# A post-norm transformer tower on eight cores: an early transfer for the first mixing product, a softmax normalised by halves, and a reordered attention

## The chip, the cores and the metric

The kernel runs on the eight cores of one Trainium2 chip, cores 0 to 3 on one die and 4 to 7 on the other. Each core computes eight of the 64 batches by itself; nothing is exchanged between cores. The metric is the device time of the slowest core, in microseconds (us). Engines are named as in the profile: PE is TensorE's matmul, PEld its weight load, DVE is VectorE, ACT is ScalarE, POOL is GpSimd, SP is SyncE, whose queue issues most transfers.

## What is computed

```python
# x: [64, 64, 75, 3] (batch, time, node, channel)
for (A, W, b, m, v, g, be), relu in three layers:      # 3 -> 128 -> 128 -> 64 channels
    x = einsum('btvc,co->btvo', x, W)
    x = einsum('uv,btvo->btuo', A, x) + b              # the 75 nodes are mixed by A
    x = (x - m) * (g * rsqrt(v + EPS)) + be
    x = relu(x)                                        # not in the last layer
h = x.mean(axis=2)                                     # 64 tokens of 64 values per batch
h = layernorm(h + attention0(h))                       # one head
h = layernorm(h + gated_experts(h))                    # 64 experts, the top 6 by a softmax; own layernorm inside
h = layernorm(h + attention1(h))                       # 16 query heads, 1 key/value head, rotary, RMS norm, causal
h = layernorm(h + moe(h))                              # 8 experts of 128, the top 2, exact gelu
```

## The kernel before, in words

Every engine has its own instruction stream, written out by hand in `build`; semaphores join them. An engine runs its stream strictly in the written order, so an instruction that waits holds up all that is behind it on its engine.

**Head.** SyncE issues the transfers: the columns `cols`, the first tokens `x_t` (`load_x(0)`), the mixing table `mix`, the constants A, W1, W2, the rest of the tokens, then all weights. ScalarE issues the identity and the two halves of the first layer's weights. POOL copies the tokens into 32-row blocks (`copy_x`, L501). TensorE starts with constant matmuls on a tile of ones (`keep_busy`, L707; they write a scratch part of a bank and are read by nobody), then a diagonal matmul (L866) that spreads the gain of layer 0, then `y_product(0)` (L714): tokens times the mixing matrix, the first 75 by 75 part of `mix`. ScalarE and VectorE split y into a high and a low part (L1298, L1585), VectorE scales the weights of layer 0 (L1569; into the tile `p_sc`, from `pT`), ScalarE rounds them (L1377), VectorE forms the low part (L1576). Then layer 0 (L723), the matmul of A (L877), ReLU on ScalarE (L1276), and the loop over 44 units of mixing (`node_mix`, L736 and L738) and layer 1 (L749 to L752).

**Tokens.** The loop over units runs from there to about 188 us. The first chunk of 256 tokens passes the first attention beside it.

**Lattice, twice 16 steps.** `spread` (L913) copies the gate weights over the channels, VectorE multiplies them with the tokens (`weighted`, L1835, into four buffers `lat_z` and `prod`), `lattice` (L921) contracts with the experts. The second chunk's first attention is woven into the first loop by `beside_first(i)` on TensorE and on VectorE; the first chunk's queries and keys into the second loop by `beside_second(i)`. Chunk 1's `att_norm(1)` (L1638) feeds `gate_T(1)` (L800). Between the loops stands a block of constant matmuls ahead of `gate_weights_T(1)`.

**Second attention, four blocks of 128 tokens.** `queries` (L967, L969), their norms (`query_norms`, L982, with an output of two columns), ACT's squares (L1402), DVE's rotary product (`rope`, L1882), POOL's rotary sum (`rope_add`, L633). `scores(n, h)` (L1003, L1007) gives eight heads of block n, `scores_max` (L1888) their maximum, `exp_bias` (POOL, L640) the bias, `softmax_exp` (ACT, L1446) eight exponentials. `softmax_sum(n)` (DVE, L1898 and L1901) sums all 16 heads and takes the reciprocal once both halves of e are ready; `softmax_divide(n)` (POOL, L646) divides the block; `weights_T(n)` (L1019) transposes it, `copy_pT` (L1456) copies it, `values_out(n)` (L1030) multiplies it with the values. Constant matmuls stand between these where TensorE has nothing to do. `fold` (L829) is 16 matmuls of one column. `take_out(c)` (L1905) takes a chunk out, `rotary_norm` and `moe_norm` (L1638) normalise it, each with a root on POOL (`root`, L587 and L589).

**Experts.** `moe_rows_T` (L1040), `router` (L1049), hidden layers, second layers, and DVE's `add_expert` (L1971).

## Time and profile before

| | us |
|---|---|
| median of three runs | 308.81 (307.71 to 308.85) |
| the profiled execution | 308.27 |
| span of its slowest core (core 4) | 306.5 |
| spans of the eight cores | 302.7 to 306.5 |
| TensorE busy on core 4 | 292.5 (95%) |
| VectorE busy | 223.9 (73%) |
| ScalarE busy | 180.5 (59%) |
| GpSimd busy | 148.2 (48%) |

The span of a core is the time from its first to its last instruction. TensorE's share counts the constant matmuls as work, so it doesn't say how much of the time TensorE is needed; the timelines around a waiting instruction do. The granted clock is the share of TensorE's full clock of 2.4 GHz that the chip let through: 1.00 or 0.50 over a short stretch, a mean of the two over a longer one.

### The profile page before, as it was taken

The numbers are of one execution on the slowest core, as the hardware profiler recorded it, in microseconds if no ns is written. First come the engines' busy times: TensorE is split into PE (matmuls) and PEld (weight loads), VectorE is DVE, ScalarE is ACT, GpSimd is POOL, SyncE is SP. The second block draws the span as 40 slices with busy tenths as digits, with TensorE's granted clock in tenths as the row PEclk, the third lists the DMA queues.
The fourth block names the chain that finished last, engine by engine and source line by source line (L and its number), as shares of the span: only waits on it lengthen the run. The fifth ranks groups of instructions, "written<-read, shape, count | busy, mean of one in ns | idle before, by whom it ended". The sixth has DMA issues, their size and how long they took to land.

```text
span 306.5 us, 6249 instructions; the slowest of 8 cores (302.7 to 306.5 us)
## 1 busy us (share of the span) xinstructions
PE 292.5 (95%) x2305; PEld 243.8 (80%) x2309; DVE 223.9 (73%) x526; ACT 180.5 (59%) x401; POOL 148.2 (48%) x216
## 2 busy tenths in 40 slices
PE   6899999999999999999999999999899999999992
PEld 4799999999989899798998988447466767678772
DVE  3647597988888888565686787778886378657785
ACT  1476768677766767685768675202132387595450
POOL 3016586767567666546455555011171229515311
PEclk9999999999999999999999999999999599999997
DMA  7980000000000000000000000000000000000000
GB/s 133 301 291 20 4 0 1 2 0 2 0 0 3 0 3 0 0 2 0 2 1 3 0 1 2 0 2 0 2 0 2 2 2 0 2 2 2 0 3 17
DMA packets 4139, 6.21 MB, mean 20 GB/s; under 512 B 1642, under 2 KB 2880, under 8 KB 3854
## 3 DMA queue, kind: packets, MB, share of 16 engines
q1 hardware_dynamic: 3678, 5.24, 6.0%
q10 hardware_dynamic: 432, 0.59, 0.9%
q8 instruction: 18, 0.29, 0.4%
q14 instruction: 11, 0.09, 0.1%
HBM read 5.69 MB, written 0.13 MB: 19 GB/s over the span
## 4 chain that ended last, share of the span: by engine, by line
PE 77%; DVE 12%; ACT 4%; issue 3%; DMA 2%; SPq 0%; POOLq 0%; POOL 0%; DVEq 0%; ACTq 0%
PE bank L736 13%; PE bank L738 12%; PE bank L723 6%; PE bank L752 5%; PE bank L921 5%; PE bank L750 5%; PE bank L749 5%; PE bank L1007 3%; PE bank L992 3%; PE bank L707 2%; PE bank L714 2%; PE bank L913 2%; DMA mix<-in_mix_dram 2%; DVE res L1971 2%; PE bank L967 1%
## 5 line engine op out<-in xcount | busy, mean ns | idle before, releaser
L1592 DVE TENSOR_TENSOR ah_l<-bank,ah_h 128x450 fp32r<-128x450 f32 (+1 forms) x88 | 53.7, 610 | 38.1 <-ACT ah_h L1283 37.0
L518 POOL TENSOR_TENSOR prod<-prod,abar 128x450 f32<-128x450 f32 (+1 forms) x44 | 45.7, 1039 | 67.3 <-ACT prod L1291 67.3
L736 PE MATMUL bank<-mix,h_sb 128*128 128x150 f32 x336 | 71.6, 294 | 0.6 <-ACT h_sb L1276 0.6
L1283 ACT ACTIVATE ah_h<-bank 128x450 fp32r<-128x450 f32 (+1 forms) x88 | 47.0, 534 | 42.0 <-PE bank L738 40.3
L738 PE MATMUL bank<-mix,h_sb 97*128 97x150 f32 x336 | 70.4, 290 | 0.0
L736 PEld LDWEIGHTS bank<-mix,h_sb 128*128 128x128 f32 x336 | 56.9, 189 | 5.6 <-ACT h_sb L1276 0.9
L738 PEld LDWEIGHTS bank<-mix,h_sb 97*128 97x128 f32 x336 | 53.4, 190 | 0.0
L1276 ACT ACTIVATE h_sb<-bank 128x512 f32<-128x512 f32 (+1 forms) x86 | 50.7, 595 | 1.8
L526 POOL TENSOR_TENSOR prod<-prod 128x444 f32<-128x444 f32 x41 | 40.2, 979 | 5.9
L723 PE MATMUL bank<-w_hl,y_hl 128*128 128x512 f32 (+1 forms) x86 | 38.0, 446 | 0.5 <-DVE w_hl L1576 0.5
L749 PE MATMUL bank<-ah_h,w_h 128*128 128x450 f32 (+1 forms) x88 | 36.2, 412 | 0.0
L752 PE MATMUL bank<-ah_l,w_h 128*128 128x450 f32 (+1 forms) x88 | 32.7, 372 | 0.8 <-DVE ah_l L1592 0.8
L750 PE MATMUL bank<-ah_h,w_l 128*128 128x450 f32 (+1 forms) x88 | 32.0, 364 | 0.0
L1603 DVE SCALAR_TENSOR_TENSOR prod<-bank,neg_b,abar 128x450 f32<-128x450 f32 (+1 forms) x44 | 29.2, 663 | 0.2
L1291 ACT ACTIVATE prod<-bank,bn_bias 128x450 f32<-128x450 f32 (+1 forms) x44 | 27.2, 618 | 1.7 <-DVE sT L1616 1.4
L1616 DVE TENSOR_REDUCE sT<-prod 128x12 f32<-128x456 f32 (+2 forms) x44 | 27.3, 621 | 0.0
L707 PE MATMUL bank<-ones 128*128 128x256 bf16 x171 | 24.9, 295 | 1.2 <-POOL ones L479 1.2
L1446 ACT ACTIVATE p_sc<-bank,p_neg,q_rms 128x64 f32<-128x64 f32 x64 | 19.7, 439 | 4.0 <-POOL p_neg L640 3.9
L707 PEld LDWEIGHTS bank<-ones 128*128 128x128 bf16 x171 | 17.4, 105 | 5.4 <-issue 1.4
L752 PEld LDWEIGHTS bank<-ah_l,w_h 128*128 128x128 f32 x88 | 16.5, 188 | 4.1 <-DVE ah_l L1592 2.8
L633 POOL TENSOR_TENSOR qr<-rope_cs 128x256 f32<-128x256 f32 x16 | 11.4, 730 | 14.7 <-DVE rope_cs L1882 14.7
L750 PEld LDWEIGHTS bank<-ah_h,w_l 128*128 128x128 f32 x88 | 16.6, 189 | 1.8
(256 smaller groups left out, 493.0 us busy)
## 6 DMA issues: line engine op xcount, KB each, us to landing
lat_w<-in_lat_w_dram SPq DMA_DIRECT2D x1, 1024.0 KB, 8.5
vw<-in_q_w_dram SPq DMA_DIRECT2D x1, 1024.0 KB, 8.4
rows<-in_rows_dram SPq DMA_DIRECT2D x1, 516.0 KB, 7.6
pT<-in_w_blocks_dram ACTq DMA_DIRECT2D x2, 256.0 KB, 5.1
vw<-in_e_w_dram SPq DMA_DIRECT2D x1, 512.0 KB, 9.3
x_t<-in_x_dram SPq DMA_DIRECT2D x1, 281.2 KB, 7.6
p_sc<-in_mask_dram SPq DMA_DIRECT2D x1, 256.0 KB, 8.6
e_w<-in_e_w_dram SPq DMA_DIRECT2D x1, 256.0 KB, 9.2
```

The costliest lines, as they stand in the source:

```text
L518: ins = tt(nodes, nodes, abar[:].unsqueeze(1).to_broadcast([CH, width // V, V]), ALU.mult)
L526: tt(both[:, :, :, 0:FOLD], both[:, :, :, 0:FOLD], both[:, :, :, V - FOLD:V], ALU.add).then_inc(folded, 1)
L707: mm(ps[:, IDLE_AT:IDLE_AT + 2 * P], ones_bf[:, 0:P], ones_bf, start=start, stop=True, skip_group_check=True)
L723: mm(h0_ps[part][0:rows_n, :], y_hl[:, g % 2, at:at + rows_n], w0_hl[:, (k % 2) * HALF * CH:(k % 2 + 1) * HALF * CH], start=True, stop=Tru ...
L736: mm(ah_ps[pair][:, at:at + 2 * V], h0_sb[:, u % 2, 0, chans], mix[:, 0], start=(q == 0), stop=False, skip_group_check=True)
L738: ins = mm(ah_ps[pair][:, at + V:at + TV], h0_sb[0:REST, u % 2, 1, chans], mix[0:REST, 1], start=False, stop=True, skip_group_check=True)
L749: mm(out, w1_h[:], high, start=True, stop=False)
L750: mm(out, w1_l[:], high, start=False, stop=False)
L752: mm(out, w1_h[:], low, start=False, stop=True).then_inc(z_done, 1)
L1276: go(h0_sb[0:rows_n, u % 2, part, :], h0_ps[part][0:rows_n, :], ACT.Relu).then_inc(h0_ready, 1)
L1283: go(ah_h[:, pair, 0:width], ah_ps[pair][:, 0:width], ACT.Copy).then_inc(ah_high, 1)
L1592: tt(ah_l[:, pair, 0:width], ah_ps[pair][:, 0:width], ah_h[:, pair, 0:width].bitcast(F32), ALU.subtract).then_inc(ah_ready, 1)
```

## The change

The part of the mixing table that `y_product(0)` reads gets a transfer of its own, `mix_first`, into a part of `h0_sb` that is not yet in use. It is issued between `cols` and the first tokens. TensorE waits for it instead of for `mix`, and for `mix` only ahead of the matmul of A. The constant matmuls around the first y product go from 22 and 16 to 14, 6 and 14. `softmax_sum` and `softmax_divide` work on eight heads at a time, and `weights_T` waits for each half apart. In the attention and the lattice loops the written order changes on TensorE, VectorE and POOL, and the numbers of constant matmuls with it; in the expert stage one second-layer matmul group is moved ahead of hidden layers in two places, and one constant matmul goes. Lines of the changed kernel are 7 to 14 further down.

```diff
+        mix_first = h0_sb[0:V, 1, 0, 0:V]
...
             sp.dma_start(cols[:], t["cols"]).then_inc(cols_in, 16)
+            sp.dma_start(mix_first, t["mix"][0:V, 0, 0:V]).then_inc(first_in, 16)
             load_x(0)
...
-            def softmax_divide(n):
-                pool.wait_ge(inv_ready, n + 1)
-                probs = p_sc[:, n % 2].rearrange("p (h s) -> p h s", s=SEQ)
-                tt(probs, probs, p_inv[:, n % 2].unsqueeze(2).to_broadcast([P, HEADS, SEQ]), ALU.mult).then_inc(p_ready, 1)
+            def softmax_divide(n, h):
+                pool.wait_ge(inv_ready, 2 * n + h + 1)
+                probs = head_rows(n, h)
+                tt(probs, probs, p_inv[:, n % 2, some_heads(h)].unsqueeze(2).to_broadcast([P, HEADS // 2, SEQ]),
+                   ALU.mult).then_inc(p_ready, 1)
...
-            keep_busy(z_ps[1], 22, True)
+            keep_busy(z_ps[1], 14, True)
             pe.wait_ge(diag_ready, 1)
             mm(mix_ps[:, 0:CH], ones[:], diag[:, 0], start=True, stop=True).then_inc(rows_done, 1)
-            pe.wait_ge(mix_in, 16)
+            pe.wait_ge(first_in, 16)
             y_product(0)
+            keep_busy(z_ps[1], 6)
             pe.wait_ge(diag_ready, 2)
             mm(z_ps[0][:, 0:P], ones[:], diag[:, 1], start=True, stop=True).then_inc(rows_done, 1)
-            keep_busy(z_ps[1], 16)
+            keep_busy(z_ps[1], 14)
...
+            pe.wait_ge(mix_in, 16)
             pe.wait_ge(consts_in, CONSTS_IN)
...
             def weights_T(n):
-                pe.wait_ge(p_ready, n + 1)
                 for half in range(2):
+                    pe.wait_ge(p_ready, 2 * n + half + 1)
                     pe.wait_ge(vw_ready, min(n + 1, BLOCKS - 1) * 2 + half + 1)
...
                 if i == 1:
-                    keep_busy(lat_ps[0], 1)
                     tokens_T(1)
...
-            keep_busy(lat_ps[1], 32)
+            keep_busy(lat_ps[1], 30)
...
-            def softmax_sum(n):
-                dve.wait_ge(e_ready, 2 * n + 2)
-                order(vec.tensor_reduce(p_sum[:, n % 2], p_sc[:, n % 2].rearrange("p (h s) -> p h s", s=SEQ), AX_X, ALU.add))
-                order.wait()
-                wait_if(dve, p_ready, n - 1)
-                vec.reciprocal(p_inv[:, n % 2], p_sum[:, n % 2]).then_inc(inv_ready, 1)
+            def softmax_sum(n, h):
+                dve.wait_ge(e_ready, 2 * n + h + 1)
+                order(vec.tensor_reduce(p_sum[:, n % 2, some_heads(h)], head_rows(n, h), AX_X, ALU.add))
+                order.wait()
+                wait_if(dve, p_ready, 2 * (n - 2) + h + 1)
+                vec.reciprocal(p_inv[:, n % 2, some_heads(h)], p_sum[:, n % 2, some_heads(h)]).then_inc(inv_ready, 1)
...
-                if i == 12:
+                if i == 13:
                     att_norm(1)
...
             scores_max(3, 1)
+            copy_values(3)
+            softmax_sum(3, 0)
             take_out(0)
-            copy_values(3)
-            softmax_sum(3)
+            softmax_sum(3, 1)
             rotary_norm(0)
```

The order at the three places that matter most follows. TensorE's first rows, before: the constant matmuls on ones, the diagonal, y, and layer 0 (L723).

```order
L707 MATMUL bank<-ones 128x256 x22
L866 MATMUL bank<-diag,ones 128x128
L714 MATMUL bank<-mix,x_rep 128x75 x3
L870 MATMUL bank<-diag,ones 128x128
L707 MATMUL bank<-ones 128x256 x16
L723 MATMUL bank<-w_hl,y_hl 128x512
```

TensorE's first rows, after.

```order
L719 MATMUL bank<-ones 128x256 x14
L878 MATMUL bank<-diag,ones 128x128
L726 MATMUL bank<-h_sb,x_rep 128x75 x3
L719 MATMUL bank<-ones 128x256 x6
L883 MATMUL bank<-diag,ones 128x128
L719 MATMUL bank<-ones 128x256 x14
L735 MATMUL bank<-w_hl,y_hl 128x512
```

Eight constant matmuls fewer stand ahead of y, which reads the table from `h_sb`, and four more behind it.

POOL's queue around the last two blocks' divisions (L646, `p_sc`) and the first root of chunk 0 behind the attention (L587, L589), before.

```order
L646 TENSOR_TENSOR p_sc<-p_sc,p_inv 128x1024
L640 TENSOR_TENSOR p_neg<-p_max,q_neg 128x8 x4
L646 TENSOR_TENSOR p_sc<-p_sc,p_inv 128x1024
L587 TENSOR_SCALAR ln_var<-ln_mv 128x2
L589 TENSOR_TENSOR ln_rstd<-ln_var,half_neg 128x2
L646 TENSOR_TENSOR p_sc<-p_sc,p_inv 128x1024
```

The same piece of POOL's queue, after.

```order
L653 TENSOR_TENSOR p_sc<-p_sc,p_inv 128x512 x2
L647 TENSOR_TENSOR p_neg<-p_max,q_neg 128x8 x4
L653 TENSOR_TENSOR p_sc<-p_sc,p_inv 128x512 x2
L594 TENSOR_SCALAR ln_var<-ln_mv 128x2
L596 TENSOR_TENSOR ln_rstd<-ln_var,half_neg 128x2
L653 TENSOR_TENSOR p_sc<-p_sc,p_inv 128x512 x2
```

Each division is two now, in the same places; the root still stands ahead of the last block's division.

VectorE's queue from the last maximum to the rotary norm (`x_rot`), before: take_out (L1905 to L1627), the copies of the values (L1894), the sum and its reciprocal (L1898, L1901).

```order
L1888 TENSOR_REDUCE p_max<-bank 128x8
L1905 TENSOR_TENSOR res<-bank,x_lat 128x128
L1624 BN_STATS ln_stat<-res 128x6 x2
L1627 BN_AGGR ln_mv<-ln_stat 128x2 x2
L1894 COPY vw<-bank 128x512 x2
L1898 TENSOR_REDUCE p_sum<-p_sc 128x16
L1901 RECIPROCAL p_inv<-p_sum 128x16
L1638 TENSOR_SCALAR x_rot<-res,ln_mv,ln_rstd 128x64 x2
```

The same piece of VectorE's queue, after.

```order
L1898 TENSOR_REDUCE p_max<-bank 128x8
L1904 COPY vw<-bank 128x512 x2
L1908 TENSOR_REDUCE p_sum<-p_sc 128x8
L1911 RECIPROCAL p_inv<-p_sum 128x8
L1915 TENSOR_TENSOR res<-bank,x_lat 128x128
L1634 BN_STATS ln_stat<-res 128x6 x2
L1637 BN_AGGR ln_mv<-ln_stat 128x2 x2
L1908 TENSOR_REDUCE p_sum<-p_sc 128x8
L1911 RECIPROCAL p_inv<-p_sum 128x8
L1648 TENSOR_SCALAR x_rot<-res,ln_mv,ln_rstd 128x64 x2
```

take_out has moved behind the copies and the first half sum. On TensorE `moe_rows_T(0)` has moved ahead of `values_out(3)`.

## Rows read from the trace of the kernel before

**Rows 1.** Head line of the page: span of the slowest core.

```profile
span 306.5 us, 6249 instructions; the slowest of 8 cores (302.7 to 306.5 us)
```

**Rows 2.** Cores view: span and mean granted clock.

```profile
core 3: 304.9 us, clock 0.987
core 4: 306.5 us, clock 0.984
core 5: 305.5 us, clock 0.987
core 6: 302.7 us, clock 0.998
```

**Rows 3.** Timeline of core 6, head: start, us, engine, line [idle before <-releaser].

```profile
3.86 0.63 POOL L501 COPY x_rep<-x_t 75x144 f32<-75x144 f32 x2
...
6.54 0.89 PE L714 MATMUL bank<-mix,x_rep 75*128 75x75 f32 x6 [0.84 <-DMA mix<-in_mix_dram]
7.54 1.91 PE L707 MATMUL bank<-ones 128*128 128x256 bf16 x16
...
12.34 0.52 PE L736 MATMUL bank<-mix,h_sb 128*128 128x150 f32 x2 [0.57 <-ACT h_sb L1276]
...
8.04 0.93 DVE L1585 SCALAR_TENSOR_TENSOR y_hl<-bank,cols,y_hl 64x225 fp32r<-64x225 f32 x2 [1.16 <-ACT y_hl L1298]
```

**Rows 4.** Timeline of core 5, TensorE, head.

```profile
8.12 1.56 PE L714 MATMUL bank<-mix,x_rep 75*128 75x75 f32 x6 [2.81 <-DMA mix<-in_mix_dram]
...
9.98 3.62 PE L707 MATMUL bank<-ones 128*128 128x256 bf16 x16
...
15.25 0.48 PE L736 MATMUL bank<-mix,h_sb 128*128 128x150 f32 x2
```

**Rows 5.** Timeline of core 3, head: POOL, VectorE, TensorE.

```profile
5.54 0.55 POOL L501 COPY x_rep<-x_t 75x144 f32<-75x144 f32 x2 [1.45 <-DMA x_t<-in_x_dram]
...
7.50 0.69 DVE L1569 TENSOR_TENSOR p_sc<-pT,gain 128x512 f32<-128x512 f32 x1 [0.52 <-DMA pT<-in_w_blocks_dram]
...
14.51 0.42 PE L736 MATMUL bank<-mix,h_sb 128*128 128x150 f32 x2
```

**Rows 6.** Core 4: timeline, then a stretch (busy by engine, PEclk, DMA share, GB/s).

```profile
13.38 0.52 PE L736 MATMUL bank<-mix,h_sb 128*128 128x150 f32 x2 [0.58 <-ACT h_sb L1276]
...
240.00:242.00 2.00, 2.00 (x25) 1.98 (x24) 0.26 (x1) 0.00 (x0) 0.00 (x0) 0.50 0.00 0
```

**Rows 7.** Core 4: an issue on SyncE's queue; size and us to landing of a transfer.

```profile
1.16 0.46 SPq L452 DMA_DIRECT2D x_t<-in_x_dram  x1
...
mix<-in_mix_dram SPq DMA_DIRECT2D x1, 150.0 KB, 5.9
```

**Rows 8.** Timeline of core 6, first lattice loop: VectorE, TensorE.

```profile
204.84 0.60 DVE L1638 TENSOR_SCALAR x_att<-res,ln_mv,ln_rstd 128x128 f32<-128x128 f32 x2
205.36 0.68 DVE L1835 TENSOR_TENSOR lat_z<-bank,lat_x 128x512 f32<-128x512 f32 x1
...
205.66 0.38 PE L800 MATMUL bank<-ident,x_att 128*128 128x128 f32 x2
```

**Rows 9.** Timeline of core 6, second attention: POOL, VectorE, TensorE.

```profile
258.43 1.40 POOL L633 TENSOR_TENSOR qr<-rope_cs 128x256 f32<-128x256 f32 x2 [1.22 <-DVE rope_cs L1882]
...
275.16 1.90 POOL L646 TENSOR_TENSOR p_sc<-p_sc,p_inv 128x1024 f32<-128x1024 f32 x1 [1.28 <-DVE p_inv L1901]
...
278.17 0.71 POOL L589 TENSOR_TENSOR ln_rstd<-ln_var,half_neg 128x2 f32<-128x2 f32 x1
...
273.57 1.22 DVE L1898 TENSOR_REDUCE p_sum<-p_sc 128x16 f32<-128x1024 f32 x1 [0.51 <-ACT p_sc L1446]
...
275.00 2.11 DVE L1638 TENSOR_SCALAR x_rot<-res,ln_mv,ln_rstd 128x64 f32<-128x64 f32 x2
...
259.98 0.38 PE L1003 MATMUL bank<-mask_bf,ident_bf 128*128 128x512 bf16 x1
...
280.09 0.44 PE L1040 MATMUL bank<-ident,x_moe 128*128 128x128 f32 x2
```

More of the change, by code:

```diff
@@ L677, in _ @@
             rope_add(1, 1)
-            key_root(1)
             rope_add(1, 2)
             rope_add(1, 3)
+            key_root(1)
             rope_add(1, 4)
@@ L689, in _ @@
             exp_bias(3, 1)
[L690 removed]
+            softmax_divide(2, 0)
+            softmax_divide(2, 1)
             root("rot", 0)
[L692 removed]
+            softmax_divide(3, 0)
+            softmax_divide(3, 1)
             root("moe", 0)
@@ L1135, in beside_second @@
                 if i == 11:
+                    queries(0, 5)
                     query_norms(0, 4)
                 if i == 12:
-                    queries(0, 5)
                     keys_T(0)
@@ L1190, in _ @@
             query_norms(1, 0)
+            query_norms(1, 1)
             values(1, 1)
+            queries(1, 2)
             values_T(1)
-            queries(1, 2)
-            query_norms(1, 1)
             weights_T(0)
@@ L1197, in _ @@
             query_norms(1, 2)
+            queries(1, 4)
             query_norms(1, 3)
-            queries(1, 4)
             queries(1, 5)
@@ L1226, in _ @@
             keep_busy(q_ps[0], 8)
+            moe_rows_T(0)
             values_out(3)
-            moe_rows_T(0)
-            keep_busy(q_ps[0], 8)
+            keep_busy(q_ps[0], 14)
             router(0)
```

54 lines of the change are left out of this document (29 added, 25 removed).

## The prediction

> **What bounds the kernel now.** I read the cores view first, then the start of each core's timeline, then the granted clock by stretches, then the timelines of the engines around the places that the change touches, and last the chain of waits.
>
> The time is that of the slowest core, and the cores differ: 302.7 us on core 6, 304.9 on core 3, 305.5 on core 5, 306.5 on core 4 [rows 2]. The profiled execution took 308.27 us around the 306.5 us of its slowest core [rows 1]; the median of the three runs shown is 308.81, 0.54 above it.
>
> The difference between cores has two places. The first is the head. The first mixing matmul (L736) starts at 12.34 us on core 6 [rows 3], at 13.38 on core 4 [rows 6], at 14.51 on core 3 [rows 5] and at 15.25 on core 5 [rows 4]. From there on, core 6 takes 302.7 - 12.34 = 290.4 us, core 3 304.9 - 14.51 = 290.4 and core 5 305.5 - 15.25 = 290.3. After the head these cores run the same 290.4 us. The second place is one stretch on core 4, which takes 306.5 - 13.38 = 293.1, so 2.7 more. Its granted clock is 0.50 at 240 to 242 us, the level of 1.2 GHz [rows 6], where core 6 keeps a mean of 0.998 over its whole span [rows 2]. It comes just after sixteen one-column matmuls (fold, L829), which keep TensorE busy in name but move little.
>
> In the head, the wait that ends last ahead of the first y product (L714) is the transfer of the whole mix table: released by "DMA mix" on core 6 at 6.54 us and on core 5 at 8.12 [rows 3, 4]. What follows y is one chain: y high on ScalarE, y low on VectorE, first-layer weights, layer 0, ReLU, mixing. On core 6 it is 12.34 - 6.54 = 5.80 us long. On core 5 TensorE had stood idle for 2.81 us ahead of y, and then its three y products took 1.56 us instead of 0.89 and the sixteen constant matmuls 3.62 us instead of 1.91 [rows 3, 4], the pace of the lower clock level. So there the chain took 7.13.
>
> **The change, part by part: head.** The part of mix that y needs, 75 by 75, gets a transfer of its own ahead of the tokens, and the whole mix is waited for only before the A matmul. What then releases y is the copy of the first tokens. The copy starts at 3.86 us on core 6 and takes 0.63 [rows 3]; it starts at 5.54 and takes 0.55 on core 3 [rows 5]. The extra issue on SyncE's queue puts the tokens' transfer back by the 0.46 us that one such issue takes [rows 7]. So y could start at 3.86 + 0.46 + 0.63 = 4.95 on core 6 and at 6.55 on core 3. The transfer of 22 KB: its row does not exist; below, nothing (it lands with the tokens, issued behind it); above, the 5.9 us of the 150 KB transfer from its issue [rows 7], by which nothing would be gained. I take it as hidden by the tokens, since it is issued first and is half their size.
>
> The gain rule of the first layer must be there too: its diagonal matmul stood behind 22 constant matmuls, now behind 14. One such matmul costs 1.91 / 16 = 0.12 us at the high level and 3.62 / 16 = 0.23 at the low [rows 3, 4], so the 8 that go are 1.0 to 1.8 us. TensorE on core 6 had been idle for 0.84 us at 6.54, so it was done with constants and diagonal at 5.70; now that is 3.9 to 4.7, ahead of the copy's 4.95. A third condition is the first weights' product (L1569), which stands ahead of y low on VectorE. It waited for its transfer until 7.50 us on core 3 [rows 5], so y low there starts at 8.19 at the earliest; y low to first mixing is 12.34 - 8.04 = 4.30 us [rows 3], giving 12.5. By the tokens it is 6.55 + 5.9 = 12.5 as well. On core 6 it is 4.95 + 5.80 = 10.8. New heads therefore lie between 10.8 and 12.5, middle 11.65, and the cold start of core 5 goes with its 2.81 us of idling. The 20 constant matmuls between y and layer 0 (16 before) are hidden: at the high level 20 x 0.12 = 2.4 us lie within the 5.80 us chain, most of which runs on the other engines. At the low level, 20 x 0.23 = 4.6 us, they would show (below).
>
> What this is worth is the slowest core's gain, not the mean. A core with the late head and no clock loss ends at 12.5 + 290.4 = 302.9. A core with the middle head and core 4's loss ends at 11.65 + 290.4 + 2.7 = 304.8. The fold stretch is not changed, and its loss hit one of the four cores shown, so among eight I expect one again, on a core with the middle head: 304.8 against 306.5, a gain of 1.7.
>
> **First lattice loop.** One constant matmul goes ahead of tokens_T(1): 0.1 us gained. att_norm(1) moves behind one more lattice product on VectorE. That norm ran 204.84 to 205.44 and the transposes that need it started at 205.66; the product put ahead of it takes 0.60 (start to start 0.68 at most) [rows 8]. 205.44 + 0.60 - 205.66 = 0.4 late, less the 0.1: a loss of 0.3. Bounds: nothing, if the product runs in the idle time that VectorE has before it; 0.68 at most. The filler cut from 32 to 30 gives nothing, since the gate weights wait for VectorE behind project(0). In the second loop keys(0) and queries(0, 0) run one step later: they fill a wait of 0.4 us and the query norms then wait as long for their square. I take 0.1 gained, between 0 and 0.4.
>
> **Softmax by halves and the attention order.** A sum of 1.22 us and a division of 1.90 us become two of each [rows 9]. A half division costs between 0.95 (half of 1.90) and 1.10, by the line through 0.70 for 256 columns (L633, two in 1.40) and 1.90 for 1024; I take 1.10, because fixed cost is visible in that line. So POOL has 0.3 us more per block, VectorE about as much, four blocks. Before the second chunk's scores this is hidden: scores(2, 0) start at 259.98 when the last rope sum on POOL ends (258.43 + 1.40 = 259.83), and POOL had idled 1.22 us before it, waiting for VectorE's rope, which stood behind the whole sum [rows 9]. Now only half a sum stands there and key_root runs after two rope sums. Walking both queues with the old durations puts the scores 0.5 earlier; bounds 0 and 1.22.
>
> The last block gives it back. Before, the division ran 275.16 to 277.06 [rows 9]. Now take_out(0) stands behind the copies and a half sum on VectorE, root("rot", 0) on POOL waits for take_out, and both halves of the last division stand behind that root: a root's power step is 0.71 [rows 9], some 1.0 with the add (estimate). By the walk the root ends at 274.75 and the division at 274.75 + 2.2 = 276.95, only 0.1 earlier. moe_rows_T(0) now stands ahead of values_out(3), so TensorE waits there for moe_norm(0); by the walk that norm is ready near 278.6 (before, its root ended at 278.17 + 0.71 = 278.88), and values_out(3) then ends where it did, at the 280.09 at which L1040 started [rows 9]. Behind the router nothing on VectorE changes, and VectorE's adds set the end there; the moved experts and the filler taken out are worth nothing. Sum for attention: -0.1, between -1.2 and +0.9.
>
> A rule bears on this. x_rot's two instructions took 2.11 us together while the division ran beside them [rows 9], though two such instructions take 0.60 on x_att [rows 8]: the second one stood until POOL was done. The Trainium skill ("SBUF — State Buffer", Who interferes with whom) says that the pair of ports shared by VectorE and GpSimd is an exclusive lock held for a whole instruction; the trace agrees. By it a half division blocks for half as long, unless the second half takes the lock before VectorE does.
>
> **Sum.** 308.27 - 1.7 (head) + 0.3 - 0.1 - 0.1 = 306.7 us; against the median shown, 2.1 less. A change under 0.5% (1.5 us) can't be told from none in this kernel.
>
> **Rivals.**
>
> No clock loss in the fold stretch. Cores 3, 5 and 6, with the same 290.4 us after the head, show none there. Then the slowest core is the late head, 302.9 + 0.1 for the other terms, and 1.8 around the span: 304.8 us. Chance 0.22.
>
> The lock held across both halves. If POOL's second half starts before VectorE's second x_rot, that one waits until 276.95, the moe norm comes 0.9 later, TensorE stands before moe_rows_T(0) and values_out(3) behind it: 307.6. For it: the 2.11 us row. Against: two instructions leave a gap. Chance 0.20.
>
> The transfer doesn't come early. If 22 KB in 75 short rows lands like the whole mix, the heads stay, and 8 constants fewer lie in a wait: 308.3. Against: the tokens, issued behind cols, land by 3.86 to 5.54. Chance 0.08.
>
> Slower: a new clock loss. TensorE will stand some 0.9 us before scores(2, 0), after query norms of two columns each (L982), with no constant matmul there. If a core that also lost its clock at the fold, or one with the late head, loses it again there for as long as core 4 did, 2.7 us come on top: 306.7 + 2.7 = 309.4, and 310.2 with the late head. It decides from a wait between the 0.84 us that cost core 6 nothing in the head and the 2.81 that cost core 5 its clock [rows 3, 4]. Chance 0.10.
>
> The Trainium skill ("TensorE: Matmul & The Clock Gate", What's actually happening) says that the low level is the default and activity releases it, which speaks against taking constants away; by it the head of a core would run at the pace of core 5, 7.13 us behind y instead of 5.80. The trace's 3.62 us agree with the low pace.
>
> **Chances.** Forecast 0.40, the rivals 0.22, 0.20, 0.08, 0.10. The forecast and the first rival lie mostly below 307.3, the second partly, the rest not: faster 0.58, same 0.33, slower 0.09. The range from 304.6 to 309.0 leaves out the far parts of the first and last rival.
>
> **What would show it.** Head: y released by the copy or by the diagonal, first mixing at 10.8 to 12.5 us on all cores, all y products near 0.9 us. Span less first mixing: 290.4 to 290.6 on cores with a clock of 1.00. Lattice: a wait before L800's successor. Attention: scores(2, 0) 0.5 earlier, then a wait before moe_rows_T(0). It is wrong if the first mixing still spreads to 15 us, if spans less heads move by over 1 us, or if a clock loss appears at a new place.

## The result, and the profile after

The changed kernel takes 309.81 us (median of 14 runs, 309.01 to 331.21; the high value is a run in a second, slower state, and such runs are left out of every ratio here) against 308.15 for the kernel before (14 runs, 306.76 to 309.81). The ratio is 1.0043, interval [1.0026, 1.0060]: slower by 0.43%. My forecast was 306.7, with a range from 304.6 to 309.0, so it missed, and on the wrong side. The size is within the 0.5% that I had called hard to tell from no change; over these runs the interval keeps clear of 1 all the same.

The profiled execution took 309.01 us. First the head line of its page, the counterpart of [rows 1].

```profile
span 307.2 us, 6267 instructions; the slowest of 8 cores (304.0 to 307.2 us)
```

The cores view of the changed kernel, as in [rows 2].

```profile
core 0: 307.2 us, clock 0.993
...
core 3: 306.9 us, clock 0.985
core 4: 304.0 us, clock 0.998
```

The head, the time up to the first mixing matmul (L748 now), on core 0 of the changed kernel, from its timeline (start, us, engine, line, idle before and releaser).

```profile
1.23 3.17 PE L719 MATMUL bank<-ones 128*128 128x256 bf16 x14 [1.23 <-POOL ones L486]
...
6.17 0.69 DVE L1579 TENSOR_TENSOR p_sc<-pT,gain 128x512 f32<-128x512 f32 x1
...
6.19 1.07 POOL L508 COPY x_rep<-x_t 75x144 f32<-75x144 f32 x2 [1.88 <-DMA x_t<-in_x_dram]
...
7.41 1.53 PE L726 MATMUL bank<-h_sb,x_rep 75*128 75x75 f32 x6 [1.73 <-POOL x_rep L508]
...
10.44 2.81 PE L719 MATMUL bank<-ones 128*128 128x256 bf16 x14
...
14.66 0.52 PE L748 MATMUL bank<-mix,h_sb 128*128 128x150 f32 x2
```

What releases y has changed as forecast: the copy of the tokens, no longer the table. But the copy waits for the tokens until 6.19 us, where it started at 3.86 and 5.54 before [rows 3, 5]. The transfers view of the changed kernel, core 0 (line, size, median us from issue to landing), tells why.

```profile
x_t<-in_x_dram SPq DMA_DIRECT2D x1, 42.2 KB, 4.4
...
h_sb<-in_mix_dram SPq DMA_DIRECT2D x1, 22.0 KB, 3.1
```

And one row of the same view of the kernel before, core 6.

```profile
x_t<-in_x_dram SPq DMA_DIRECT2D x1, 42.2 KB, 2.6
```

Over the eight cores the tokens took 2.6 to 4.2 us from issue to landing before (mean 3.4) and take 3.6 to 5.0 now (mean 4.25), on top of an issue that is 0.53 us later. The mean start of the copy went from 4.67 to 6.08 us.

The copy itself was longer too, on six of the eight cores: 0.84 to 1.07 us where it takes 0.55 on the other two. On these six VectorE's product of the first weights (L1579) was running when the copy started, as in the lines above; before, the copy was over on every core when that product started. With the head part alone (kernel 1 below) it took 0.55 us on the three cores where the product was over by then. So y waited up to 0.5 us more.

The second thing in the head is the pace. The fourteen constant matmuls (constants from here on) take 3.17 us, 0.23 each, the low pace of [rows 4]. Before, twenty-two took 3.85 to 4.88 us, less than the 5.0 that 22 take at that pace: the last of them ran faster. Now four of eight cores run y at the low pace (1.53 us for the three products). On three of these the diagonal matmul ahead of y was slow already (0.8 us, against 0.39 at the high pace), on the fourth it took 0.49 and TensorE then stood idle for 2.48 us. Three more cores lose the pace right after y: their granted clock reads 0.50 to 0.72 over the stretches from 8 to 12 us. From y to the first mixing it took 6.81 us on average, 6.24 before. y itself came 0.53 earlier (mean 7.04 against 7.58). The two cancel: the first mixing starts at 13.86 us on average (12.83 to 15.70), before at 13.81 (12.34 to 15.33).

Behind the head, the span less the first mixing was 290.4 us on a core without a clock loss there; now it is 304.0 - 12.83 = 291.17 on core 4, 291.1 to 291.2 on cores 1, 3 and 7, and 292.5 to 292.6 on cores 0, 2, 5 and 6. So 0.8 us are lost on every core. They are lost here, in the timeline of core 4 around the last division (the counterpart of [rows 9]).

```profile
275.38 2.04 POOL L653 TENSOR_TENSOR p_sc<-p_sc,p_inv 128x512 f32<-128x512 f32 x2
...
278.53 0.71 POOL L596 TENSOR_TENSOR ln_rstd<-ln_var,half_neg 128x2 f32<-128x2 f32 x1
...
275.44 2.03 DVE L1648 TENSOR_SCALAR x_rot<-res,ln_mv,ln_rstd 128x64 f32<-128x64 f32 x2 [0.33 <-POOL ln_rstd L596]
...
279.28 0.60 DVE L1648 TENSOR_SCALAR x_moe<-x_rot,ln_mv,ln_rstd 128x128 f32<-128x128 f32 x2 [1.14 <-POOL ln_rstd L596]
281.51 0.29 DVE L1915 TENSOR_TENSOR res<-bank,x_lat 128x128 f32<-128x128 f32 x1 [1.62 <-PE bank L1044]
...
282.50 0.43 DVE L1930 TENSOR_TENSOR ah_h<-bank,ah_h 64x256 fp32r<-64x256 f32 x1
...
279.94 0.44 PE L1054 MATMUL bank<-ident,x_moe 128*128 128x128 f32 x2 [0.93 <-DVE x_moe L1648]
280.31 1.15 PE L1044 MATMUL bank<-vw,pT 128*64 128x64 f32 x32
281.39 1.70 PE L719 MATMUL bank<-ones 128*128 128x256 bf16 x14
282.98 0.27 PE L1063 MATMUL bank<-r_wh,ah_h 128*128 128x8 f32 x1
```

Read it from TensorE. It stands 0.93 us before moe_rows_T(0) (L1054) for VectorE's x_moe, and values_out(3) (L1044) stands behind it. VectorE's take_out(1) (L1915) waits 1.62 us for values_out(3); the low part of ah_h (L1930) is behind take_out(1), and the router (L1063) starts 0.05 us after it. Counted from the first mixing, weights_T(3) comes 0.64 us earlier than before, and the router 0.80 later: 282.98 - 12.83 = 270.15 against 281.69 - 12.34 = 269.35. From there on both kernels run alike.

The third thing is the clock. Stretches of core 0 of the changed kernel (busy by engine, PEclk, DMA share, GB/s), the counterpart of [rows 6].

```profile
240.00:242.00 2.00, 1.75 (x28) 1.75 (x28) 0.10 (x1) 0.00 (x0) 0.77 (x2) 0.85 0.00 0
242.00:244.00 2.00, 2.00 (x14) 1.17 (x14) 1.90 (x7) 1.28 (x5) 0.23 (x1) 0.50 0.00 0
```

Four of the eight cores lose their clock near 240 us, where two did before, at a price of 1.4 us each. The slowest core is one of them: 14.66 + 291.15 + 1.4 = 307.2.

### The profile page after: what moved, and what is told of

It is laid out like the page before. It is cut to its first block, busy times and chain, and to the rows that moved or that the text cites. A ratio compares the mean times of both kernels' runs of the same rounds, so it can differ in the third digit from the quotient of the medians.

```text
span 307.2 us, 6267 instructions; the slowest of 8 cores (304.0 to 307.2 us)
## 1 busy us (share of the span) xinstructions
PE 292.6 (95%) x2304; PEld 243.7 (79%) x2308; DVE 224.5 (73%) x534; ACT 180.2 (59%) x401; POOL 149.3 (49%) x220
## 4 chain that ended last, share of the span: by engine, by line
PE 76%; DVE 14%; issue 4%; ACT 3%; POOL 1%; DMA 1%; SPq 0%; POOLq 0%; DVEq 0%; ACTq 0%
PE bank L748 13%; PE bank L750 12%; PE bank L735 6%; PE bank L764 5%; PE bank L762 5%; PE bank L761 5%; PE bank L935 5%; PE bank L719 3%; PE bank L1021 3%; PE bank L726 3%; PE bank L927 2%; PE bank L1006 2%; DVE res L1981 2%; PE bank L981 2%; DMA x_t<-in_x_dram 1%
## 5 line engine op out<-in xcount | busy, mean ns | idle before, releaser
L748 PE MATMUL bank<-mix,h_sb 128*128 128x150 f32 x336 | 71.5, 294 | 0.0
L748 PEld LDWEIGHTS bank<-mix,h_sb 128*128 128x128 f32 x336 | 56.8, 189 | 4.9 <-issue 0.7
L594 POOL TENSOR_SCALAR ln_var<-ln_mv 128x2 f32<-128x2 f32 x12 | 2.6, 220 | 33.8 <-DVE ln_mv L1637 33.6
```

Source lines behind the costliest of these rows:

```text
L748: mm(ah_ps[pair][:, at:at + 2 * V], h0_sb[:, u % 2, 0, chans], mix[:, 0], start=(q == 0), stop=False, skip_group_check=True)
```

## The experiments

Thirteen kernels, one of them (5) run twice. Each of their ratios is against runs of the kernel before made beside them, whose medians were 308.33 to 308.61. "Behind the head" is the span less the start of the first mixing matmul on a core without a loss; "loss" counts cores of the profile with a granted clock under 1.00 between 236 and 248 us.

| kernel | median, us | ratio to before | mean head | behind the head | loss |
|---|---|---|---|---|---|
| before | 308.15 | 1 | 13.81 | 290.4 | 2 of 8 |
| changed | 309.81 | 1.0043 [1.0026, 1.0060] | 13.86 | 291.15 | 4 |
| 1 head alone | 308.42 | 0.9987 [0.9968, 1.0006] | 14.47 | 290.4 | 4 |
| 2 old head | 309.87 | 1.0033 [1.0010, 1.0056] | 14.53 | 291.1 | 4 |
| 3 rows behind | 308.39 | 0.9988 [0.9965, 1.0012] | 14.39 | 289.75 | 6 |
| 4 small part behind tokens | 306.91 | 0.9934 [0.9904, 0.9964] | 12.56 | 290.25 | 6 |
| 5 both repairs | 306.65 | 0.9948 [0.9922, 0.9973] | 12.18 | 289.8 | 6 |
| 6 constants in fold | 308.02 | 0.9983 [0.9960, 1.0006] | 12.39 | 290.9 | 5 |
| 7 halves alone | 309.02 | 1.0015 [0.9987, 1.0043] | 13.90 | 291.0 | 6 |
| 8 small part ahead, old constants | 308.53 | 0.9995 [0.9972, 1.0018] | 13.53 | 290.45 | 6 |
| 9 fold left out | 305.51 | 0.9907 [0.9872, 0.9941] | 12.22 | 289.4 | 5 |
| 10 whole sums, new order | 308.63 | 1.0005 [0.9985, 1.0026] | 12.31 | each with a loss | 7 |
| 11 few constants | 307.72 | 0.9968 [0.9943, 0.9993] | 12.44 | 289.8 | 6 |
| 12 constants in the loop | 308.78 | 1.0013 [0.9988, 1.0037] | 12.01 | 291.55 | 4 |
| 13 both repairs again | 306.48 | 0.9943 [0.9917, 0.9969] | 12.52 | 289.75 | 6 |
| 14 before, constants in the loop | 311.41 | 1.0101 [1.0074, 1.0128] | 13.77 | 291.9 | 6 |

The column behind the head repeats within 0.1 to 0.3 us between cores and is the sharp one; the mean head of one profile moves by 0.3 to 0.7 us without a cause in the program (13.86 and 14.47 with the new head, 13.81 and 14.53 with the old, 12.18 and 12.52 for kernel 5).

**1. The head part alone, on the kernel before.**

```diff
+            sp.dma_start(mix_first, t["mix"][0:V, 0, 0:V]).then_inc(first_in, 16)
             load_x(0)
...
-            keep_busy(z_ps[1], 22, True)
+            keep_busy(z_ps[1], 14, True)
```

> The kernel before with the head part of the change alone: the transfer of the 75 by 75 part ahead of the tokens, and 14, 6 and 14 constant matmuls. Theory 1, the head gains nothing: in the changed kernel the token copy starts at 5.41 to 6.85 us on the eight cores, where it started at 3.86 to 5.54 before, so y starts at 6.11 to 7.87 instead of 6.54 to 8.60, and four to seven of the cores then run the chain behind y at the low pace (three y products in 1.53 us instead of 0.86). Heads 12.8 to 15.7 us, behind them the 290.4 us of before: time within 0.5 us of the kernel before, and spans less heads of 290.4 on cores without a clock loss. Rival, the head is worth the 1.7 us that I predicted and the loss lies all behind it: heads 10.8 to 12.5 us, time 1.7 us below the kernel before.

308.42 us, 0.9987 [0.9968, 1.0006]. The heads are 13.55 to 15.67 us and behind them is the 290.4 of before. Core 5 shows both halves of the failure in its timeline.

```profile
7.15 0.55 POOL L504 COPY x_rep<-x_t 75x144 f32<-75x144 f32 x2 [3.22 <-DMA x_t<-in_x_dram]
...
7.84 1.53 PE L717 MATMUL bank<-h_sb,x_rep 75*128 75x75 f32 x6 [2.85 <-POOL x_rep L504]
```

The head gains nothing; the 1.7 us are not there.

**2. The changed kernel with the head of before.**

```diff
-            sp.dma_start(mix_first, t["mix"][0:V, 0, 0:V]).then_inc(first_in, 16)
...
-            keep_busy(z_ps[1], 14, True)
+            keep_busy(z_ps[1], 22, True)
```

> The changed kernel with the head of before: no transfer of its own, 22 and 16 constant matmuls. Theory 1: nothing is lost or gained against the changed kernel, so the time is 309.3 to 310.3 us, 1.2 to 1.7 above the kernel before, all of it behind the head, and spans less heads stay at 291.2. Rival, the new head gains 1.7 us that are hidden by losses elsewhere: 311.5 us. A second rival, the new head costs on average because the cores run it at the low pace: 308.8 or less.

309.87 us, as the changed kernel, with 291.1 behind the head. The loss against the kernel before stays when the old head comes back, so it isn't the head's.

**3. moe_rows_T(0) behind values_out(3) again.**

```diff
-            moe_rows_T(0)
             values_out(3)
-            keep_busy(q_ps[0], 14)
+            moe_rows_T(0)
+            keep_busy(q_ps[0], 8)
```

> The changed kernel with moe_rows_T(0) behind values_out(3) again, and 8 constant matmuls ahead of the router instead of 14. Theory 2: in the changed kernel TensorE stood 0.93 us before moe_rows_T(0) until VectorE's x_moe was done, values_out(3) ended 0.8 us later than before, and take_out(1), the low part of ah_h and the router behind it were 0.8 us later, while weights_T(3) was 0.64 us earlier than before. So this kernel should give back both: router(0) 1.4 us earlier than in the changed kernel, spans less heads 289.8 instead of 291.2, time 308.4. Rival, the norm itself is late (VectorE's second x_rot stands until GpSimd has done both halves of the division, 2.03 us), and the router waits for it in either order: at most 0.3 us gained, 309.5.

308.39 us, as forecast, with 289.72 to 289.77 behind the head. The timeline of its core 0:

```profile
280.27 1.15 PE L1044 MATMUL bank<-vw,pT 128*64 128x64 f32 x32
...
280.62 0.60 DVE L1648 TENSOR_SCALAR x_moe<-x_rot,ln_mv,ln_rstd 128x128 f32<-128x128 f32 x2 [1.14 <-POOL ln_rstd L596]
...
281.36 0.44 PE L1054 MATMUL bank<-ident,x_moe 128*128 128x128 f32 x2
...
282.95 0.27 PE L1063 MATMUL bank<-r_wh,ah_h 128*128 128x8 f32 x1 [0.28 <-DVE ah_h L1930]
```

values_out(3) now runs while VectorE makes x_moe, and take_out(1) waits for it for 0.25 us only, not 1.62. The router comes 282.95 - 14.18 = 268.77 us behind the first mixing, 1.38 earlier than in the changed kernel. The late norm is harmless as long as nothing that others wait for stands behind it on TensorE. The experiment also takes six constants away. In the changed kernel its fourteen lay in the wait for ah_h (the router started 0.05 us behind it). Here they would have kept TensorE until some 283.2 us (281.63 + 14 x 0.114, an estimate from their pace in the changed kernel), 0.27 past the router's start. So at least 1.1 of the 1.38 us are the order's, and the rest needs the smaller number as well.

**4. The kernel before, with the small transfer behind the first tokens.**

```diff
             load_x(0)
+            sp.dma_start(mix_first, t["mix"][0:V, 0, 0:V]).then_inc(first_in, 16)
```

> The kernel before with the transfer of its own for the 75 by 75 part, but issued behind the first tokens and ahead of the whole table, and with the 22 and 16 constant matmuls of before. Theory 1, what made the head late is the small transfer ahead of the tokens: here the token copy starts at 3.9 to 5.5 us as before, the part lands with or just behind it, y starts at 5.5 to 7 us, and more constants keep TensorE from standing idle, so heads are 11.5 to 14 us and the time is 1 to 1.5 us below the kernel before. Rival, it is the short rows of the small transfer itself that take long wherever it stands: y starts at 6.5 to 8.6 us as before, time within 0.5 us.

306.91 us, 0.9934 [0.9904, 0.9964], 1.7 below the kernel before: this is the gain that I had forecast for the head, and one line placed otherwise brings it. The transfers of its core 0:

```profile
x_t<-in_x_dram SPq DMA_DIRECT2D x1, 42.2 KB, 3.1
...
h_sb<-in_mix_dram SPq DMA_DIRECT2D x1, 22.0 KB, 4.7
```

The small part is slow behind the tokens (3.6 to 5.7 us), but the tokens keep their place, and the copy of them and the diagonal go on meanwhile. y starts at 5.78 to 7.43 us, and only one core runs it at the low pace. Heads are 11.48 to 12.78 us on seven cores, and 14.97 on that one.

**5. Both repairs together**, on the changed kernel, with constants 22 and 16.

```diff
-            sp.dma_start(mix_first, t["mix"][0:V, 0, 0:V]).then_inc(first_in, 16)
             load_x(0)
+            sp.dma_start(mix_first, t["mix"][0:V, 0, 0:V]).then_inc(first_in, 16)
...
-            moe_rows_T(0)
             values_out(3)
+            moe_rows_T(0)
```

> The changed kernel with both repairs: the small transfer behind the first tokens with the 22 and 16 constant matmuls of before, and moe_rows_T(0) behind values_out(3). Theory 1 and theory 2 are independent of one another, so the parts add: heads as in the kernel before with the small transfer behind the tokens (mean 12.56 us in its profile, 1.25 less than before), spans less heads 289.7 on cores without a clock loss (0.7 less than before). Time 306.9 - 0.7 = 306.2 us, 0.7 to 0.9% below the kernel before. Rival: a clock loss just behind fold has hit six of eight cores with the early heads and four of eight with the late ones, so what the heads gain is eaten by losses of 1.4 to 3 us there: 307 us.

306.65 us, 0.9948 [0.9922, 0.9973]; mean head 12.18, and 289.8 behind the head. On cores without a clock loss the two gains add up. It beats both kernels. But its ratio is no lower than that of kernel 4, though 0.5 us less stand behind the head: that the second gain reaches the time is not shown.

**6. Eight constant matmuls between the halves of fold**, on kernel 5.

```diff
             fold(0)
+            keep_busy(score_ps[0], 8)
             fold(1)
```

> The kernel with both repairs, and eight constant matmuls between the two halves of fold. Theory 3: fold's sixteen matmuls of one column keep TensorE busy for 1.9 us with little work, and the clock falls behind them, in four of eight cores of the changed kernel's profile, at a price of 1.4 us (up to 3.1). Eight constants cost 8 x 0.12 = 1.0 us on every core, so spans less heads are 290.7 on all cores and no granted clock under 1.00 is seen between 236 and 248 us: time equal to the kernel with both repairs, within 0.7 us, but with spans closer together. Rival: fold isn't the cause and the losses stay: 1.0 us slower.

308.02 us. Behind the head there are 290.9 us, 1.1 more (eight constants at 0.12 us are 1.0), and five cores still lose their clock, four of them for 3 us. Theory 3 in this form falls.

**7. Halves alone, nothing moved**, on the kernel before.

```diff
-            softmax_divide(0)
+            softmax_divide(0, 0)
+            softmax_divide(0, 1)
```

> The kernel before with the softmax sum and division by halves alone, nothing moved. Theory: a half sum with its reciprocal is 0.67 + 0.20 us and a half division 1.02, so each block costs VectorE 0.25 us and GpSimd 0.14 more; scores(2, 0) come 0.2 us later, and since moe_rows_T(0) still stands behind values_out(3), nothing else shows: spans less heads 290.4 to 290.7. Rival, the first half lets weights_T start early and this is what gained 0.5 us in the attention of the changed kernel: 289.9. Second rival, x_rot waits 2.03 us for both halves of the last division and delays the router: 291.

309.02 us, 1.0015 [0.9987, 1.0043]; 291.0 behind the head, 0.6 more than before. Nearly all of it is there when scores(2, 0) start (0.58). I had expected 0.2. From the start of block 1's sums, VectorE came to its next instruction after 1.62 us where it took 1.42 with a whole sum. Another 0.35 is there before that, in block 0's division on GpSimd, with all rope sums behind it in its queue. First the row of core 7 of this kernel.

```profile
252.30 2.04 POOL L650 TENSOR_TENSOR p_sc<-p_sc,p_inv 128x512 f32<-128x512 f32 x2
```

The same division in the kernel before, core 6.

```profile
248.81 1.90 POOL L646 TENSOR_TENSOR p_sc<-p_sc,p_inv 128x1024 f32<-128x1024 f32 x1
```

Counted from the first mixing (15.62 and 12.34 us) it starts at 236.68 instead of 236.47, since the maximum that GpSimd waits for ahead of it stands behind the two half sums on VectorE, and takes 0.14 longer.

**8. The small transfer ahead of the tokens, with the 22 and 16 constants of before.**

```diff
+            sp.dma_start(mix_first, t["mix"][0:V, 0, 0:V]).then_inc(first_in, 16)
             load_x(0)
...
             keep_busy(z_ps[1], 22, True)
```

> The kernel before with the small transfer ahead of the tokens, as in the changed kernel, but with the 22 and 16 constant matmuls of before. It splits the head's failure in two. Theory 1a, the late tokens: the token copy starts at 5.4 to 7.2 us and y at 6.3 to 8.0 in any case. Theory 1b, the constants: the eight more ahead of y end near 5.5 us instead of 4.4, TensorE stands for about 1 us less, so y runs in 0.89 us on most cores, not 1.53 (of the eight cores of the head alone, five ran it slower than 0.86), and heads are 0.5 to 1 us earlier: mean 13.6 instead of 14.5, time 307.9 us. If it is only the tokens, 308.4.

308.53 us, 0.9995 [0.9972, 1.0018]; mean head 13.53, copies from 5.40 to 8.13 us. The mean of all core spans over the runs is 0.29 us below that of the kernel before here, 0.26 above it with the head alone, and 1.30 below it in kernel 4. So of the 1.6 us between kernels 1 and 4, the place of the transfer is 1.0 and the constants are 0.6. Both theories have their part.

**9. fold's one-column matmuls left out**, on kernel 5.

```diff
-                for e in range(half * EXPERTS1 // 2, (half + 1) * EXPERTS1 // 2):
-                    ins = mm(out_ps[:, fold_at + e:fold_at + e + 1], e1_w[0:D, e * HID1:(e + 1) * HID1], gb_col[0:D, 1:2],
-                             start=False, stop=True, skip_group_check=True)
```

> The kernel with both repairs, with fold's sixteen matmuls of one column left out (so the bias of the last layer's norm isn't folded into the experts' biases). It asks what the clock loss near 240 us hangs on, after eight constants between the two halves of fold left it on five of eight cores. Theory 3, fold's one-column matmuls bring it: spans less heads are 289.7 - 1.9 = 287.8 on all eight cores, and no granted clock under 1.00 between 236 and 248 us. Rival: it comes from what stands before and behind fold (query norms with outputs of two columns, scores with 64 rows, a level that a core brings along), and then cores with a loss of 1.4 to 3 us remain, with 289.2 to 290.9.

305.51 us, and five cores still lose their clock. Behind the head it is only 0.4 us shorter, not 1.9: fold had covered a wait. Its core 1 and core 7 of kernel 5 have the same head, 11.79 us. First the timeline of core 1 without fold.

```profile
237.09 0.38 PE L1013 MATMUL bank<-mask_bf,ident_bf 128*128 128x512 bf16 x1 [1.33 <-POOL qr L640]
```

The stretches of the same core around it (PEclk is the third number from the right).

```profile
236.00:238.00 2.00, 0.91 (x11) 0.70 (x13) 0.85 (x6) 0.00 (x0) 1.84 (x4) 0.98 0.01 4
238.00:240.00 2.00, 2.00 (x23) 1.72 (x19) 1.07 (x3) 0.59 (x3) 0.03 (x1) 0.50 0.00 0
```

Core 7 of kernel 5, with fold, the same stretches.

```profile
236.00:238.00 2.00, 2.00 (x19) 1.75 (x20) 0.81 (x6) 0.00 (x0) 1.84 (x4) 0.99 0.01 4
238.00:240.00 2.00, 2.00 (x25) 1.93 (x22) 0.40 (x1) 0.07 (x1) 0.00 (x0) 0.50 0.00 0
```

The clock falls at the same moment with fold and without, so the loss doesn't need fold's matmuls. But in their place TensorE stands idle for 1.33 us: that a stretch of little work at this place brings the loss, whether fold or a wait, is not excluded by this kernel.

**10. Whole sums and divisions in the new order**, on kernel 5.

```diff
-            softmax_sum(0, 0)
...
-            softmax_sum(0, 1)
+            softmax_sum(0)
```

> The kernel with both repairs, with the softmax sum and the division over all sixteen heads again, in the places of the second halves; all of the new order stays. Halves alone on the kernel before made the span less head 0.6 us longer (290.98 against 290.4), nearly all of it ahead of scores(2, 0). Theory 4, the halves cost this in the new order too, and the gain in the attention comes from the order of TensorE and GpSimd alone: scores(2, 0) at least 0.3 us earlier, spans less heads 289.2 to 289.4, time 306.1 to 306.4. Rival, in the new order the halves are what lets VectorE's rope of the last heads go first: whole sums put scores(2, 0) 0.4 to 0.6 us later, spans less heads 290.3, time 307.2.

308.63 us, 2.0 above kernel 5, more than even the rival said; theory 4 falls. Core 3, VectorE and POOL:

```profile
249.58 1.22 DVE L1902 TENSOR_REDUCE p_sum<-p_sc 128x16 f32<-128x1024 f32 x1
...
251.17 1.90 POOL L653 TENSOR_TENSOR p_sc<-p_sc,p_inv 128x1024 f32<-128x1024 f32 x1 [1.27 <-DVE p_inv L1905]
253.03 0.46 POOL L627 TENSOR_TENSOR k_t<-k_t,k_s 128x128 f32<-128x128 f32 x1
```

Block 0's whole division stands ahead of the key product and of all rope sums on GpSimd. By halves, only a second half of 1.04 us was left there, since the first had run in GpSimd's idle time. So the halves and the new order belong together. Against the 290.4 us of the kernel before, the halves alone are +0.6 and both are -0.6. The order with whole sums is at most +2.2 (292.6 on core 7, which has a short clock loss near 258 us in it); less the 1.4 us that one loss near 240 costs, the 293.1 to 293.2 of four other cores come to +1.4 (an estimate).

**11. Fewer constants where the transfer is well placed**, kernel 5 with 14, 6 and 14.

```diff
-            keep_busy(z_ps[1], 22, True)
+            keep_busy(z_ps[1], 14, True)
...
+            keep_busy(z_ps[1], 6)
```

> The kernel with both repairs, but with the 14, 6 and 14 constant matmuls of the changed kernel. With 22 constants ahead, five of eight cores start y right behind the constants and the diagonal, at 5.4 to 6.3 us, without a wait; the small transfer lands near 6. Theory 1b, constants ahead of y keep TensorE at its pace: with 14 it stands for 1 to 1.5 us more, y is not earlier than 5.4 to 6.2, and on two to five of eight cores it runs in 1.1 to 1.5 us instead of 0.89 and the chain behind it in 7 instead of 5.8: mean head 12.5 to 13 against 12.18, time 0.3 to 1 us above the kernel with both repairs. Rival, fewer constants are a gain where the transfer is early: y at 5.4 to 5.8 on all cores, heads of 11.3 to 11.7, time 0.5 us below it.

307.72 us, 0.9968 [0.9943, 0.9993]. Its median is 1.1 us above kernel 5, by the ratios it is 0.6, and the two intervals overlap. The mean head is only 0.26 later, but one core stands out, and it is the slowest. Its head (core 7):

```profile
8.13 1.56 PE L726 MATMUL bank<-h_sb,x_rep 75*128 75x75 f32 x6 [2.84 <-DMA h_sb<-in_mix_dram]
...
15.74 0.52 PE L748 MATMUL bank<-mix,h_sb 128*128 128x150 f32 x2
```

Cores with an early transfer gain (heads of 11.17 to 11.59 us), the late one loses, and the time is that of the late one. A repeat of kernel 5 had one such core as well (16.11 us) among the eight of its profile, so the heads of these profiles don't decide it. The mean of all core spans over the runs does, in the sense of theory 1b: it is 0.88 us below that of the kernel before here, and 1.49 and 1.67 below it in the two groups of runs of kernel 5.

**12 to 14. Ten constants in the second lattice loop**, on kernel 5 and on the kernel before, and kernel 5 again.

```diff
+                if i in (9, 10):
+                    keep_busy(out_ps, 2)
+                if i in (2, 6, 8, 11, 12, 13):
+                    keep_busy(out_ps, 1)
```

> The kernel with both repairs, and ten constant matmuls in steps 2, 6, 8 to 13 of the second lattice loop, where TensorE waits 0.15 to 0.2 us in each step for VectorE's product. With fold left out the clock fell at the same time behind the first mixing (225 to 227 us behind it) although the program was 2 us further on, so what it hangs on stands ahead of fold. Theory 5, it is the loop with its short waits: the constants lie in the waits and cost nothing, at most one core of eight has a clock under 1.00 between 236 and 248 us, spans less heads are 289.8 to 290.1 on the others, time 305.3 to 305.8. Rival, the loss has nothing to do with work there: five to seven of eight cores lose it as before, time 306.7 or, where the constants show, 307.

> The kernel with both repairs once more, as the control on this chip and for the size of its gain: 306.4 to 306.9 us, 0.3 to 0.8% below the kernel before, base of 289.8 us behind the head, and five to seven of eight cores with a clock loss near 240 us.

> The kernel before with the same ten constant matmuls in its second lattice loop. Theory 5: the kernel before loses its clock near 240 us too, on two of eight cores in its profile but on four to six in kernels that differ from it in the head alone; with the constants no more than one core does, spans less heads stay at 290.4 to 290.6, and the time is 0.5 to 1 us below the kernel before. Rival: no change, or slower by what the constants cost.

Kernel 12 took 308.78 us and kernel 14 took 311.41, against 306.48 of kernel 5 and 308.44 of the kernel before beside them: 2.3 and 3.0 slower. Two rows of the loop with the constants (kernel 12, core 7, TensorE):

```profile
228.74 0.38 PE L719 MATMUL bank<-ones 128*128 128x256 bf16 x2
229.05 0.65 PE L934 MATMUL bank<-prod,lat_w 128*64 128x256 f32 x4
```

The waits of 0.15 to 0.2 us were no slack: ten constants made the stretch behind the head 1.8 us longer, 0.18 each. Each product of VectorE is fed by a spread that TensorE issues behind the constants; that this is the reason is argued from the order, not shown. Four and six cores still lose their clock. Theory 5 falls. The expectation also says that the program was 2 us further on with fold left out; that was a misreading, it was 0.34 us further on (scores(0, 0) at 237.09 instead of 237.43).

## Why the prediction was wrong

**Head: wrong, the largest term.** I took the small transfer as hidden by the tokens and the tokens as late by one issue, 0.46 us. It failed at this second half: the tokens came 1.4 us later, because the transfer itself lay ahead of them, not its issue alone (with it behind them, kernel 4 against kernel 8, the cores are 1.0 us faster on average). My bounds for the small transfer asked only when it lands, not what it does to the one behind it. Two more conditions of y were too early: the copy, taken at 0.63 us, took up to 1.07 beside VectorE's product, and the diagonal, which I had counted done at 3.9 to 4.7 us by the constants alone, was done at 5.2 to 5.7. I also took 5.80 us from y to mixing for all but the late cores; with eight constants fewer ahead it was 6.81 on average. I had the rows for it, 3.62 against 1.91 us [rows 3, 4], and used them only for y behind an idle core. New heads of 10.8 to 12.5 us were forecast and 12.8 to 15.7 came: 1.7 forecast, nothing measured (kernels 1 and 2). With the transfer behind the tokens (kernel 4) seven of eight heads are 11.5 to 12.8, and the time falls by 1.7.

The Trainium skill ("TensorE: Matmul & The Clock Gate", What's actually happening), which I had cited against this change, says that the low level is the default and that activity releases it; the trace agrees, with fourteen constants in 3.17 us and y in 1.53. I had given it the pace of one core, not a rival with a chance.

**Clock loss: the size of the sample was wrong.** From one loss in four cores shown I expected one in eight, on a middle head. The kernel before had two of eight, the second on a core that I had not seen; the changed kernel and the experiments show four to seven. I named fold as its place, and kernel 9 shows that the loss comes without fold's matmuls too, kernel 6 that eight constants between them don't keep it away. With half the cores or more hit, the slowest core of the profile carries a loss in all but two of them (in kernel 2 a core without one is as slow), and a loss on it can't be forecast away. Its price of 2.7 us is met on some cores; 1.4 is more frequent.

**Lattice loops: right in mechanism, without effect.** The transposes that wait for x_att come 0.19 us later behind the head (0.3 forecast), and gate_weights_T(1) 0.20. The second loop gives 0.08 of it back (0.1 forecast). By weights_T(0) nothing is left (-0.03): in the 2.3 us ahead of it the new order does the same work in 0.15 us less, with no wait in either kernel. I had carried the loss to the sum as if nothing behind it could take it up.

**Attention up to weights_T(3): right.** scores(2, 0) came 0.41 earlier behind the head (0.5 forecast), weights_T(3) 0.64. A half division takes 1.02 us (1.10 taken); the last one ends at 277.42, 276.93 on core 6's clock of [rows 9], forecast 276.95.

**The tail: wrong by a missing row.** I had the norm's root ready near 278.6, and let moe_rows_T(0) follow it; but x_moe stands between them, two instructions of 0.60 us together, as for x_att [rows 8]. With it, TensorE waits until 279.45 on that clock, and values_out(3), take_out(1), ah_h and the router are each 0.8 us late. I forecast -0.1 for the attention and +0.8 was measured (kernels 2 and 3).

**The rivals.** The lock held across both halves (0.20): its mechanism is what the trace shows, x_rot runs 2.03 us to the end of the second half; its price, 0.9, is close to the 0.8 measured. But the norm was not later than before (root at 278.75 against 278.88 us [rows 9] in the same count); it was the reader moved ahead of it that made the price. That rival's time, 307.6, still counted the head's gain. The transfer that doesn't come early (0.08) had the head right for another reason, and 308.3. Without the head's gain, and with 0.8 us for the tail instead of the 0.1 gained, the sum is 308.27 + 0.8 = 309.1, against 309.01 in the profiled execution. The ratio of 1.0043 is 1.3 us, so 0.5 of it are not accounted for by the tail; by the mean core over all runs (306.30 against 304.91 to 305.11) it is 0.4 to 0.6. More clock losses in the new order would do it; that is not shown. The other two didn't come: no clock loss in the fold stretch (0.22), where four of eight cores had one, and a new one before scores(2, 0) (0.10), where TensorE stood for 0.21 us on core 4 and not the 0.9 of that rival, and where no core's granted clock is under 1.00.

**Open.** What the clock loss near 240 us hangs on. Constants in fold, fold left out, and constants in the loop ahead of it leave it; fold replaced by full matmuls with no wait was not tried. Why the tokens land later behind a transfer half their size is open as well; that they do is shown: on average 4.8 and 4.7 us after their issue with it ahead (kernels 1 and 8), 3.7 with it behind (kernel 4).

## What to carry to other kernels

A small transfer put ahead of an urgent one cost 0.9 us more than its issue here: ask for the landing time of the one behind it, and try the small one behind. When an instruction moves in time, look for what the other engines do beside it at its new place. When a reader is moved ahead in an in-order stream, walk to the last instruction that it reads, and list who waits for what now stands behind it. The slowest of eight cores is set by what hits some of them, so a constant matmul that looks idle in the good core's trace may be there for the bad one; and a change that pays only with its new order can't be judged by half of it.

## What the runs showed of the hardware

Two instructions of GpSimd issued back to back held up VectorE's x_rot like one: 2.04 us for the two halves, 2.03 for x_rot, with no gap in which the second x_rot started. The Trainium skill ("SBUF — State Buffer", Who interferes with whom) tells of a lock held for an instruction; here, read so, the next instruction of the same engine took it before the waiting one did.

The granted clock doesn't always tell a cold start. On core 0 of the changed kernel the stretch from 0 to 16 us reads 1.00, while y took 1.53 us and the first fourteen constants 3.17; on core 3, where y took as long, it reads 0.50 from 8 to 14 us. The pace has to be read from the matmuls' own durations there.

On the cores of the changed kernel a copy of the tokens on GpSimd that started while VectorE's 128x512 product ran took 0.84 to 1.07 us, and 0.55 where it started ahead of the product.

The same transfer of 42.2 KB took 2.6 to 4.2 us on the eight cores of one execution. A single core's head is no basis for the slowest one's.
